# Attention and sparse experts in one kernel: expert half-columns from step 48 of the attention on, three query groups per key load, and own buffers for row tiles 4 to 7

### What is the reference?

```python
xn = layernorm(x)                      # x: 4 x 4096 x 1024, float32
q, k, v = xn @ Wq.T + bq, xn @ Wk.T + bk, xn @ Wv.T + bv    # 16 heads of 64
q, k = rope(rmsnorm(q)), rope(rmsnorm(k))
pattern = square(q @ k.T / 64) * causal                     # no softmax
s = xn + (pattern @ v) @ Wo.T
# 8 experts, the best 2 of each row, softmax over the two gates
g = silu(sum_e gate_e * (xn @ We[e] + be[e]))
out = x + s * g
```

### What does the change do?

It does four things. (1) The expert tiles are run in 57 turns (`turns`) in place of 39: tiles 0 to 17 with the left columns alone, tiles 18 to 38 with both halves, then tiles 0 to 17 with the right columns alone; the first 18 are gathered and turned twice, and their result rows are stored by halves. Weight blocks 0 to 7 are cast before the attention, 8 to 15 at steps 8 to 102, each half with its own semaphore. The experts are spread over steps 48 to 344 (before: 192 to 412) and the output projection over steps 412 to 632 (before: 476 to 632). (2) The query groups 0, 1 and 2 of a pair of heads use one load of keys and values (1.5 MB) in place of two loads. (3) The normalised rows of row tiles 4 to 7 have buffers of their own, and their statistics and normalisation stand beside the first group's query tiles, later than before in the engines' order. (4) From unit 32 on a round has three steps, with the value products one round behind; the planner's costs are new; the scatters of the routing are issued between the last tiles of the projections; the gathers of the expert results are put in another order.

```diff
-CH_FROM, CH_TO = 96, 206
-O_FROM, O_TO = 238, 316
+CH_FROM, CH_TO = 48, 344
+O_FROM, O_TO = 412, 632
+HALF_FIRST = 18
+PAIRED = 32
...
-    units = ([(qg, w) for w in range(C2) for qg in range(2)]
-             + [(2, w) for w in range(C2)] + [(3, w) for w in range(C2)])
+    units = ([(qg, w) for w in range(C2) for qg in range(3)]
+             + [(3, w) for w in range(C2)])
...
-    load_of = [n // 2 if n < 2 * C2 else n - C2 for n in range(NQ)]
-    NL = 3 * C2
-    kv_groups = [2 + ld // C2 for ld in range(NL)]
-    kv_base = [0, 0, 4096, 8192, 12288, 0, 4096, 8192, *[0, 8192] * 8]
+    load_of = [n // 3 if n < 3 * C2 else n - 2 * C2 for n in range(NQ)]
+    NL = 2 * C2
+    kv_groups = [3 + ld // C2 for ld in range(NL)]
+    kv_base = [None, *[0, 6144] * 3, 0, *[8192, 0] * 4]
...
+    turns = ([(k, (0,)) for k in range(HALF_FIRST)]
+             + [(k, (0, 1)) for k in range(HALF_FIRST, NTILE)]
+             + [(k, (1,)) for k in range(HALF_FIRST)])
+    NM = len(turns)
     chunks = [("T", 0, 0)]
-    for k in range(NTILE):
-        chunks.append(("H", k, 0))
-        if k + 1 < NTILE:
-            chunks.append(("T", k + 1, 0))
-        chunks.append(("H", k, 1))
+    for m in range(NM):
+        if m + 1 < NM:
+            chunks.append(("T", m + 1, 0))
+        for half in turns[m][1]:
+            chunks.append(("H", m, half))
...
+        half_area = [4, 5, 8, 9, 10, 12, 6, 0, 13, 14, 15, 1, 2, 3, 7, 11]
...
-        xnbf = [sb2[:, 1024 * i:1024 * i + 1024] for i in range(4)]
+        xnbf = [sb2[:, a:a + 1024]
+                for a in (0, 1024, 2048, 3072, 23808, 24832, 25856, 28704)]
...
+        def xn_buf(rc):
+            return xnbf[rc if 4 <= rc < 8 else rc % 4]
...
-            if rc >= 4:
-                E.wait_ge(s_tr, rc - 3)
-                if rc - 4 < RCO:
-                    E.wait_ge(s_xno[rc % 4], 16 * (rc // 4))
-            E.activation(xnbf[rc % 4], xbuf[rc % 8], AF.Identity,
+            if rc >= 8:
+                before = rc - (8 if rc < 12 else 4)
+                E.wait_ge(s_tr, before + 1)
+                if before < RCO:
+                    E.wait_ge(s_xno[rc % 4], 16 * (before // 4 + 1))
+            E.activation(xn_buf(rc), xbuf[rc % 8], AF.Identity,
...
-                    if kind == "K" and q == (3 if g == 0 else 0):
+                    if (kind, q) == (("Q", 3) if g == 0 else ("K", 0)):
                         act_rstd(E, g + 1)
-                    if kind == "K" and q == 3 and g == 0:
+                    if kind == "Q" and q == 3 and g == 0:
                         for r in range(4):
                             act_norm(E, 4 + r)
...
-            cast_at = {2 + 8 * i: j for i, j in enumerate(
-                (13, 14, 15, 0, 1, 2, 3, 7, 5))}
+            cast_at = {round_at(step): KI + i for i, step in enumerate(
+                (8, 24, 40, 54, 66, 78, 90, 102))}
...
-                        if (k, half, lo) == (0, 0, 0):
-                            E.wait_ge(s_we, 16 * 2 * KI)
-                        pe_half(E, c, lo, hi, places[k][1])
+                        if lo == 0 and (k == 0 or
+                                        (k, half) == (HALF_FIRST, 1)):
+                            E.wait_ge(s_we[half], 16 * KI)
+                        pe_half(E, c, lo, hi, places[k][1], at[j])
...
```

More of the change, by code:

```diff
@@ L130, in build_program, with round_at @@
     end = [first[n] + steps_in[n] for n in range(NQ)]
-    start_of = {first[n] // 2: n for n in range(NQ)}
-    z_of = {(end[n] - 1 + LAG) // 2: n for n in range(NQ)}
-    load_of = [n // 2 if n < 2 * C2 else n - C2 for n in range(NQ)]
-    NL = 3 * C2
-    kv_groups = [2 + ld // C2 for ld in range(NL)]
-    kv_base = [0, 0, 4096, 8192, 12288, 0, 4096, 8192, *[0, 8192] * 8]
+    NPAIRED = PAIRED
+    s_at, a_at = [], []
+    for n in range(NQ):
+        size = 2 if n < NPAIRED else 3
+        for i in range(first[n], end[n], size):
+            s_at.append(range(i, min(i + size, end[n])))
+    NB = len(s_at)
+    NPB = end[NPAIRED - 1] // 2
+    for b in range(NB + 1):
+        if b < NPB - 1:
+            a_at.append(range(max(0, 2 * b - LAG), max(0, 2 * b - LAG + 2)))
+        elif b < NPB + 1:
+            done = 2 * NPB - 8 + 4 * (b - NPB + 1)
+            a_at.append(range(done, done + 4))
+        else:
+            a_at.append(s_at[b - 1])
+    def round_at(step):
+        return next(b for b in range(NB) if step in s_at[b])
+    start_of = {b: shapes[s_at[b][0]][0] for b in range(NB)
+                if shapes[s_at[b][0]][1] == 0}
+    z_of = {b: shapes[i][0] for b in range(NB + 1) for i in a_at[b]
+            if i + 1 in end}
+    load_of = [n // 3 if n < 3 * C2 else n - 2 * C2 for n in range(NQ)]
+    NL = 2 * C2
+    kv_groups = [3 + ld // C2 for ld in range(NL)]
+    kv_base = [None, *[0, 6144] * 3, 0, *[8192, 0] * 4]
     def kv_after(ld):
@@ L206, in two_banks, with turn_to @@
                 max(free_at(j), free_at(j + 1), now),
-                sum(pairs_left((j, j + 1), now)[:1])))
-        at = [([], []) for _ in range(NB + LAG // 2)]
+                sum(pairs_left((j, j + 1), now)[:2])))
+        def turn_to(kind):
+            nonlocal pe, array
+            if array != kind:
+                pe += SWITCH
+                array = kind
+        at = [([], []) for _ in range(NB + 1)]
         done = 0
@@ L258, in fill @@
                         act += 2.2
-        for b in range(NB + LAG // 2):
+        for b in range(NB + 1):
             if b < NB:
-                for i in (2 * b, 2 * b + 1):
+                for i in s_at[b]:
                     off, mask = shapes[i][3:5]
@@ L303, in plan @@
                     if by_a < by_v:
-                        act, z_who[z_of[b]] = by_a, "A"
+                        act, z_who[z_of[b]] = by_a - 0.12, "A"
                     else:
-                        dve, z_who[z_of[b]] = by_v, "V"
-                fill(b, 1, sorted(free_at(j) for j in range(7))[1])
+                        dve, z_who[z_of[b]] = by_v - 0.08, "V"
+                if b < NB:
+                    fill(b, 1, sorted(free_at(j) for j in range(7))[1])
         assert done == NP
@@ L429, in build_program, with kv_place @@
         TX = f32(sb2, 26576, NTILE)
-        kv = [we[5] if ld == 0 else sb2 for ld in range(NL)]
+        def kv_place(ld, group):
+            if ld == 0:
+                return ((we[11], 2048 * group) if group < 2
+                        else (sb2, 12288))
+            return sb2, kv_base[ld] + 2048 * group
         qT = [sb2[:, 17408 + 512 * i:17920 + 512 * i] for i in range(4)]
@@ L435, in build_program @@
         zst = ([sb2[:, 26656 + 512 * i:27168 + 512 * i] for i in range(2)]
-               + [early[:, 512 * i:512 * i + 512] for i in range(4)])
+               + [sb2[:, a:a + 512] for a in range(14336, 16384, 512)])
         xs = [sb2[:, 27680 + 1024 * i:28704 + 1024 * i] for i in range(2)]
@@ L479, in build_program @@
         s_wo = sem("ld_wo")
-        s_we = sem("ld_we")
+        s_we = [sem(f"ld_we{half}") for half in range(2)]
         s_x = [sem(f"ld_x{i}") for i in range(8)]
@@ L505, in build_program @@
         s_kv = [sem(f"ld_kv{i}") for i in range(C2)]
+        s_kvl = [sem(f"ld_kv_late{i}") for i in range(2)]
         s_qT = [sem(f"ld_q{i}") for i in range(4)]
@@ L607, in store_z, with store_rows @@
                         in_=zst[i]).then_inc(s_zout[i], 16)
[L609 to L613, removed]
+        def store_rows(E, m):
+            k, parts = turns[m]
+            for half in parts:
+                wait_chunk(E, chunk_no["H", m, half])
+            lo, hi = 512 * parts[0], 512 * parts[-1] + 512
+            E.dma_start(out=y_d[k * 128:(k + 1) * 128, lo:hi],
+                        in_=yst[m % 2][:, lo:hi]
+                        ).then_inc(s_yo[m % 2], 16)
         def z_place(E, n):
@@ L630, in wait_pat_free, with wait_row_free, wait_turned_free @@
                 E.wait_ge(s_vm, 2 * RC)
[L632 to L635, removed]
+        def wait_row_free(E, m):
+            if m >= 2:
+                E.wait_ge(s_yo[m % 2], 16 * (m // 2))
+            elif m == 0:
                 E.wait_ge(s_vout[2], 16 * (RC // 2 // 3))
             else:
-                for i in range(2, 6):
-                    E.wait_ge(s_zout[i], 16 * (ZEARLY // 6))
+                E.wait_ge(s_vm, 2 * RC)
+        def wait_turned_free(E, m):
+            if m < 2:
+                E.wait_ge(s_vout[0], 16 * ((RC // 2 + 2) // 3))
         def y1_half(rc, half):
@@ L742, in sync_program @@
                         load_rope(E, g + 2)
+            wait_stores(E, NG - 2)
+            E.wait_ge(s_vout[1], 16 * ((RC // 2 + 1) // 3))
+            E.wait_ge(s_vm, 2 * RC)
+            load_kv_groups(E, 0, 2, 3, s_kvl[0])
             E.wait_ge(s_var, NKQ)
-            E.wait_ge(s_kst[0], 16 * (NKQ // 4))
-            load_kv(E, 2)
-            copy_at = {100 + 8 * rc: rc for rc in range(ROWS_IN)}
+            load_kv_groups(E, 1, 2, 3, s_kvl[1])
```

(58 more changed lines are left out.)

264 lines of the change are left out of this document (144 added, 120 removed).

### What does the profiler show before the change?

The page is one execution under the profiler, slowest core; times in us unless marked ns, Lnnn a source line. Parts: engine busy times, 40 slices in busy tenths (PEclk is TensorE's granted clock), DMA queues, the critical chain, the costliest instruction groups (busy, mean ns, idle before and its releaser), DMA issues.

```text
span 1118.3 us, 20697 instructions; the slowest of 8 cores (1105.9 to 1118.3 us)
## 1 busy us (share of the span) xinstructions
PE 929.2 (83%) x5698; PEld 352.7 (32%) x5784; DVE 651.7 (58%) x1011; ACT 677.5 (61%) x831; POOL 425.1 (38%) x384
## 2 busy tenths in 40 slices
PE   0808989898999965667879999999999778888985
PEld 0404444444445421222223333333333222222222
DVE  2429798989996553557634333343444545566665
ACT  3324646464455254568855666676667897868890
POOL 3215555565566764200011221221221415425466
PEclk9958999999999986679899999999999999989998
DMA  9992626354789999999364465656553999978973
GB/s 181 221 230 80 195 85 189 106 163 100 180 193 199 193 147 148 169 175 160 112 178 145 145 213 194 199 184 215 185 191 113 253 317 239 232 181 158 230 147 94
DMA packets 99881, 196.81 MB, mean 176 GB/s; under 512 B 14888, under 2 KB 50856, under 8 KB 99584
## 3 DMA queue, kind: packets, MB, share of 16 engines
q0 software_dynamic: 31120, 84.23, 36.2%
q1 hardware_dynamic: 60272, 78.49, 26.3%
q10 hardware_dynamic: 8384, 32.77, 9.2%
HBM read 163.21 MB, written 63.77 MB: 203 GB/s over the span
## 4 chain that ended last, share of the span: by engine, by line
PE 61%; DMA 13%; DVE 8%; issue 7%; ACT 5%; SPq 5%; another core or an unknown queue 0%; POOL 0%; DVEq 0%; ACTq 0%; POOLq 0%
PE ps L1004 12%; PE ps L819 12%; PE ps L932 10%; PE ps L865 10%; PE ps L951 9%; DMA s_we<-yslots,s_idx 5%; PE ps L967 3%; DMA s_sb<-qsp 3%; ACT s_sb L1193 2%; DVE s_sb L1547 2%; DMA yslots<-s_sb 2%; DMA xnrows<-s_sb 2%; PE ps L989 2%; SPq L692 1%; DMA yslots<-s_early 1%
## 5 line engine op out<-in xcount | busy, mean ns | idle before, releaser
L1193 ACT ACTIVATE s_sb<-ps 128x1024 bf16<-128x1024 f32 (+2 forms) x490 | 425.3, 919 | 175.8 <-PE ps L932 162.7
L932 PE MATMUL ps<-s_sb 64*128 64x512 bf16 (+3 forms) x1232 | 199.7, 373 | 80.3 <-ACT s_sb L1193 28.2
L951 PE MATMUL ps<-s_sb 128*64 128x512 bf16 (+3 forms) x1232 | 182.3, 378 | 3.7 <-ACT s_sb L1215 1.6
L819 PE MATMUL ps<-s_we 128*128 128x512 bf16 x747 | 174.6, 385 | 3.0 <-ACT s_we L1144 1.2
L1004 PE MATMUL ps<-s_we,s_sb 128*128 x589 | 162.1, 384 | 7.1 <-issue 3.7
L1547 DVE CAST s_sb<-ps 128x1024 bf16<-128x1024 f32 x78 | 94.8, 1216 | 97.2 <-PE ps L932 95.6
L932 PEld LDWEIGHTS ps<-s_sb 64*128 64x128 bf16 x1232 | 55.1, 94 | 225.0 <-issue 219.6
L865 PE MATMUL ps<-s_we 128*128 128x512 bf16 x496 | 119.0, 395 | 2.1 <-DVE s_we L1347 0.7
L1779 POOL TENSOR_TENSOR s_sb<-s_we 128x512 bf16<-128x512 f32 x64 | 80.4, 1277 | 89.7 <-DVE s_we L1347 89.6
L1347 DVE SCALAR_TENSOR_TENSOR s_we<-ps,s_bkT,s_we 128x512 f32<-128x512 f32 x128 | 88.7, 744 | 33.5 <-ACT s_sb L1164 33.0
L819 PEld LDWEIGHTS ps<-s_we 128*128 128x128 bf16 x768 | 73.9, 99 | 89.6 <-issue 8.3
(11 more groups left out here) (134 smaller groups left out, 929.0 us busy)
## 6 DMA issues: line engine op xcount, KB each, us to landing
s_we<-x SPq DMA_DIRECT2D x44, 512.0 KB, 10.0
s_we<-we POOLq DMA_DIRECT2D x16, 1024.0 KB
s_sb<-kvsp ACTq DMA_DIRECT2D x8, 2048.0 KB, 15.5
s_sb<-kvsp ACTq DMA_DIRECT2D x8, 1536.0 KB, 16.6
yslots<-s_sb POOLq DMA_DIRECT2D x20, 512.0 KB
yslots<-s_early POOLq DMA_DIRECT2D x19, 512.0 KB
s_we<-rope SPq DMA_DIRECT2D x8, 1024.0 KB, 11.6
kvsp<-s_sb SPq DMA_DIRECT2D x32, 256.0 KB, 10.0
```

Of the source, the lines that this page charges most:

```text
L819: mm = E.matmul(ptri[n % 3][:, eo * 512:(eo + 1) * 512], w[c // 4][:, c % 4 * D + ki * 128: c % 4 * D + ki * 128 + 128], xnT[g % 2][:, ki ...
L932: mm = E.matmul(bank(slot[i][0] + u)[:, off:512], kv[load_of[n]][64 * u:64 * u + 64, at:at + 128], qT[n % 4][64 * u:64 * u + 64, off:512], ...
L951: mm = E.matmul(pz[64 * u:64 * u + 64, off:512], kv[load_of[n]][:, at + u * 64:at + u * 64 + 64], pat[i % NPAT][:, u * 512 + off:(u + 1) * ...
L1193: E.activation(both_heads(pat[i % NPAT], off), pair(i, off), AF.Square).then_inc(s_act, 1)
```

### How long did it take before?

| | |
|---|---|
| median of 3 runs | 1115.79 us |
| the profiled execution, span of its slowest core | 1118.3 us |
| spans of the 8 cores | 1105.9 to 1118.3 us |
| TensorE matmul busy | 929.2 us (83%) |
| TensorE share of the chain that ended last | 61% |
| VectorE / ScalarE / GpSimd busy | 651.7 / 677.5 / 425.1 us |
| HBM read / written | 163.21 / 63.77 MB |

### Faster or slower?

New time over old: 1.046, so slower.

The changed kernel is slower: 1162.15 to 1172.49 us in four runs, median 1167.8 us, and 1.046 times the kernel before, with a 95% interval of 1.041 to 1.051. The forecast was 1072 us.

The account below looks back on a forecast made before the run. The prediction took three places to be bounded by something other than matrix work: waits, idle TensorE time in unfilled attention, and gathers. It summed 1116 - 14 - 23 (net, attention) - 7 = 1072 us, range 1050 to 1097.

Parts of the forecast that it names:

- The first group of row tiles: Before the attention: own buffers end ScalarE's 14.3 us store wait, behind TensorE's 25.5 us wait for key norms; 14 us won.
- The load of a query block at 444 us: Early attention: fewer key and value reads and longer runs per key load shrink a 36.29 us wait; 5 us, clock included.
- The early filler: Attention from 420 to 550 us: expert work from step 48 fills three quarters of TensorE's 40.3 us idle time, 30 us.
- The second turning: Expert tiles: 18 turned twice, 144 additional transposes, a quarter as wide, estimated to cost 12 us.
- The output part: End of kernel: expert-row gathers of 22.88 and 24.70 us on the chain matter less as experts end earlier; 7 us won.
- The way to the other side: Early filled stretch: gathers queue behind late casts, second halves wait, TensorE stands some 50 us; about 1122 us, slower given 0.05.

### Why was the prediction wrong?

The forecast was 1072 us, 44 us less than before; the kernel takes 1168 us. The main causes are two side effects of moving work earlier. First, 18 expert tiles are gathered and turned twice, 20 us between steps 192 and 412. Second, the output projection stands ahead of the landing of the attention results that it multiplies, 26 us. With the projection's start moved from step 412 to 444 and nothing else, the kernel took 1141 and 1143 us. With both spreads put back (experts over steps 192 to 412, output projection over 476 to 632) it took 1159 us; with the double turns and the order of GpSimd's loads undone besides, 1118.6 us, 1.0012 times the kernel before (0.997 to 1.005). Steps and their times below are those of the median core in one profiled run of each kernel.

**The first group of row tiles: forecast 14 us won; attention began 8 us later.** The forecast took ScalarE's wait of 14.3 us for the store of normalised rows to be the limit, so that its end would bring TensorE's work forward. That wait went, but between 28 and 80 us the DMA engines are full in both kernels (share 1.03 and 1.09 before, 1.03 and 1.06 after), and VectorE waited 16.8 us for the store of a key tile instead, both waits ending near 75 to 78 us. The Trainium skill, "DMA: Bandwidth & Descriptors", section "Issuing engines are not separate DMA queues", says that transfers started by different engines run on the same 16 DMA engines and interleave. By that rule the store of a key tile shares the full engines with all other transfers, whichever engine started it; the trace agrees, with its share of 1.06 from 55 to 80 us and the wait of 16.8 us. The second normalisation had been moved behind the query tiles, so from 80 to 100 us TensorE was busy 1.76 us, where it had been 15.21, and its longest wait in this part grew from 25.5 to 32.3 us. The failed step is that the 14 us of the removed wait would be won. It costs little in the end: with this part put back as before the attention began at 395 us instead of 401, was not ahead at step 412 (872 and 871 us), and the time was 1.039 of before against 1.046, with overlapping intervals.

**The load of a query block at 444 us: forecast 5 us won with the clock; nothing won.** The forecast read its 36.29 us on the chain that ended last as a wait of TensorE. TensorE was busy 21.18 us of them and waited 5.7 us for this load. In the changed kernel it stood 22.9 us for the keys of the third query group at step 24: the chain shows their load begin at 422 us, behind the last stores of the values, and take 27.79 us. The later gathers stood as well, and step 48 came 19 us later than before, 8 us of them from the later start. Doing that query group 24 steps later removed the stand and gave a new one for a query block, up to 27.9 us; step 56 came at 486 us instead of 484. The DMA engines' share was 1.03 from 392 to 420 us and 0.95 from 420 to 475, but it was 1.12 and 1.04 before the change, without such a stand; whether the volume or the order of the loads is the limit here stays open. It is made up later: the kernel with old spreads, single turns and the old load order was also 17 us behind at step 48 and 7 us ahead at step 412, so these parts of the change cost nothing in the end. Part of the lag is bookkeeping: by the shapes of the units the new order has 416 queries in the mean step of the first 192, the old one 384.

**The early filler: forecast 30 us carried; measured 1 us, too little to tell from nothing.** With the double turns in both, the early spread reached step 412 at 871 us and the late one at 872. The step that failed is "about three quarters of this idle time can carry expert work". Idle time of TensorE on the slowest core from 475 to 850 us is 35.6 us before and 35.7 us after, each the sum of length less busy time over the windows of the trace: the filler did fill the first stretch (idle 18.3 us, then 9.4), and the idle time came back later, in waits for gathered rows (20.4 us in the changed kernel; 6.3 us with the old spreads) and where the filler ends before the output part begins. Squares by ScalarE and VectorE are needed for the same 640 steps wherever the filler stands.

**The second turning: forecast 12 us; measured 20 us.** Steps 192 to 412 took 300 us with it and 280 without. The transposes alone were sized well, 10.9 us for 144 of them. The rest is what goes with a turn: on the slowest cores TensorE was idle 18.4 us of this stretch with the double turns and 10.2 without, and waits for the gathers (6.3 against 0.8 us) and for a row buffer (7.1 us) show in it. The forecast priced a turn by TensorE's own time.

**The output part: forecast 7 us won; measured 16 us lost.** The forecast looked at the gathers on the chain and took them to be off it because the experts end earlier. The failed step is that the projection, beginning earlier, would only win: the forecast did not ask for its other input. The attention results of the first three query groups are complete only at step 384, in the old order of units as in the new. Before, the first product that multiplies them came 100 steps behind that; now it came 42 steps behind. On the slowest core their last store landed at 869 us, the eight loads were issued from 869.9 to 876.4 us among full DMA engines (share 1.04 from 870 to 890 us) and the last took 24.4 us, while TensorE had come to the first product at 890 us. The trace shows nothing on TensorE for the 11.1 us until that load had landed, the attention's products included, which stand behind it in the program (on the other cores the stand was 2.4 to 15.4 us): 8.48 us busy of 20 from 890 us on, at a granted clock of 0.62, a mix of the levels of 1.2 and 2.4 GHz. Steps 412 to 440 took 43 us instead of 20, and 7 us of this came back later. With the start at step 444 the first product came 70 steps behind, no core stood for it over 0.3 us, steps 412 to 440 took 21 us, the stretch from 890 us had 16.75 us at full clock, and the kernel took 1142 us instead of 1168 (17 us less by the median core of the profiled runs). A second fault lies beneath it: the loads of the attention results were moved behind twelve gathers in GpSimd's order. With the late start at step 476 TensorE stood 16.2 us for them; with these loads ahead of the gathers' wait, as before, and single turns, steps 476 to 520 took 52 us and not 67.

**The way to the other side** that the forecast named, gathers behind casts and a late second half, came true in kind and was undersized with its 1122 us. TensorE did wait 20.4 us for gathered rows; but the largest stand was at the other end of the kernel, and the second turning cost 20 us and not 12.

The sum as measured, by steps of the median core: at step 412 the changed kernel is behind by -7 (all the rest of the change) + 25 (double turns, as 872 - 847) - 1 (early spread) = 17 us; the output part adds 16, the tail 2. That is 35 us of median span (1113 to 1148). The double turns are 25 us by this column and 20 between steps 192 and 412; the kernel with double turns was 5 us behind already at step 192, where its filler begins, and why is not known. The time of the slowest core went up by more, 42 us between the two profiled runs; why the cores spread more widely was not tried.

### What carries over to other kernels?

When work is moved earlier in a statically ordered kernel, list for each moved piece all inputs, the step at which the last of them is made, and its store and load behind that; here a first product 42 steps behind its input instead of 70 cost 26 us. In a stretch where the DMA engines are full, a removed wait for one transfer may come back as the wait for the next, as 14.3 us became 16.8 us here. Splitting a job in two to start it sooner must be priced with the gather, the turning, the copies and the row stores of the second pass, here 1.1 us a tile (20 us for 18) against 0.6 us of transposes. And a transfer's length on the chain is not what the engine waits for it: here 36.29 us stood for a wait of 5.7 us.

### What did the hardware show that was not expected?

Loads of 384 KB under way while the DMA engines were full (share 1.04 and 1.02 from 870 to 890 us) took 16.9 to 24.4 us from issue to landing in the changed kernel, and 25.5 to 37.7 us in the kernel with the old spreads, single turns and the old load order, where they caused no stand: they were issued from 863 to 867 us, and the first product that needs them came at 915 us. And idle time moved rather than vanished: TensorE's busy time was 929.2 us before and 930.2 us after, though the filler was spread over 76 more steps and 144 transposes were added.
